# Low parts of the weight chunks: from GpSimd and VectorE in turn to VectorE alone outside the heads

### What is the reference?

```python
def block(x):                       # x: (4, 512, 1024) float32
    n = layernorm(x)
    q, k, v = (n @ W.T + b for W, b in ((Wq, bq), (Wk, bk), (Wv, bv)))   # 1024 x 1024 each
    att = softmax(causal(q @ k.T / sqrt(32)))                            # per head, 32 heads
    x = x + (att @ v) @ Wo.T + bo
    n = layernorm(x)
    code = sum(((qweight[p] >> shift) & 1) << p for p in range(4))       # one 4-bit code per weight
    w_l = take_along_axis(lut4, code, axis=1)                            # 1024 x 1024, 16 entries per row
    # w_h: the same with 8 bits and lut8; a token takes it where its norm is over 64
    y = where(norm(n) > 64, n @ w_h.T, n @ w_l.T) + bias
    return x + y
```

### What was edited?

All low parts of chunks 2 to 11 (the values, and the first chunks of the second group of queries and keys) and of chunks 27 to 39 (the output projection from its fourth chunk on, and the last layer) are made by VectorE. GpSimd keeps chunks 0 and 1, and of chunks 12 to 26 the even ones. On VectorE one low part now stands behind every three lookup operations of the value stage, where one stood behind every six; the low parts of chunks 27 to 29 stand ahead of their slot's lookup operations and not behind them; in the last layer four low parts are put between the steps of the layer norm and the others. GpSimd's adds of the last bias (the loop at its end) have no low parts ahead of them any more.

```diff
@@ -129,7 +129,7 @@
 
 def by_vector(n):
 
-    return n >= RING and n % 2 == 1
+    return V_CHUNK <= n < SLOT_CHUNK - 2 or n >= WO_CHUNK + RING or n > V_CHUNK and n % 2 == 1
 
 
 def lows_before(n):
@@ -565,7 +565,6 @@
                 for t in range(OWN):
                     pool.memset(max_cols[i][:, t, ROW_MASK + t:ROW_MASK + t + 1].bitcast(F32), 1.0)\
                         .then_inc(max_cols_set, 1)
-            split_lo(pool, 2)
             for n in range(3, SLOT_CHUNK):
                 if n == SLOT_CHUNK - 1:
                     negative(0)
@@ -588,13 +587,9 @@
                     t = (s - HEADS) // 2 + OWN
                     pool.wait_ge(late_loaded, (OWN + 2) * 16)
                     pool.tensor_tensor(x1[t], x1[t], bo_all, ALU.add).then_inc(x_bias_done, 1)
-            for n in range(WO_CHUNK + 2 * RING, CHUNKS):
-                if n in (F_CHUNK, F_CHUNK + 2):
-                    t = (n - F_CHUNK) // 2
-                    pool.wait_ge(stats_done, TILES + t + 1)
-                    rstd(ln_mv[:, t:t + 1, 1], [ln_rs[:, i, t:t + 1] for i in range(4)])
-                if not by_vector(n):
-                    split_lo(pool, n)
+            for t in range(OWN):
+                pool.wait_ge(stats_done, TILES + t + 1)
+                rstd(ln_mv[:, t:t + 1, 1], [ln_rs[:, i, t:t + 1] for i in range(4)])
             for t in range(OWN):
 
                 pool.wait_ge(xn_done, TILES + t + 1)
@@ -898,10 +893,11 @@
                 .then_inc(tables_done, 1)
             dve.wait_ge(tables_done, 6)
             qk_lo_part(0, Q)
-            look_up(2)
+            split_lo(dve, V_CHUNK)
+            look_up(1)
             qk_lo_part(0, K)
-            for n in range(RING, SLOT_CHUNK - 2, 2):
-                look_up(LOOKS_BEFORE_LOW * (n - RING + 2) // 2)
+            for n in range(RING, SLOT_CHUNK - 2):
+                look_up(LOOKS_BEFORE_LOW * (n - V_CHUNK) // 2)
                 split_lo(dve, n)
             look_up(DQ_BEFORE - 1)
             qk_lo_part(1, Q)
@@ -935,9 +931,11 @@
                         dve.scalar_tensor_tensor(attT_lo[:, index, :], tr_ps[:, 0:QN], bias[:, V, index:index + 1],
                                                  attT_hi[:, index, :].bitcast(F32), ALU.add, ALU.subtract)\
                             .then_inc(tr_free, 1)
+                n = chunk_of_slot(s - 1)
+                if n is not None and by_vector(n) and s > HEADS:
+                    split_lo(dve, n)
                 look_up(dq_until(s))
-                n = chunk_of_slot(s - 1)
-                if n is not None and by_vector(n):
+                if n is not None and by_vector(n) and s < HEADS:
                     split_lo(dve, n)
                 for g, m in qk_parts_of_slot(s):
                     qk_lo_part(g, m)
@@ -971,22 +969,26 @@
                                       x1T_hi[cols].bitcast(F32), ALU.subtract).then_inc(x_lo_done, 1)
 
             x1_statistics(0)
+            split_lo(dve, F_CHUNK)
             x1_normalize(0)
             x1_statistics(1)
             x1_lo(0)
             split_lo(dve, F_CHUNK + 1)
             x1_normalize(1)
+            split_lo(dve, F_CHUNK + 2)
             x1_lo(1)
             split_lo(dve, F_CHUNK + RING)
 
             dve.wait_ge(squares_done, OWN)
             dve.tensor_scalar(chosen, norm_sq[:, :], THRESHOLD_SQ, None, ALU.is_gt)
             dve.tensor_tensor(worst, norm_sq[:, 0:1], norm_sq[:, 1:2], ALU.max).then_inc(worst_done, 1)
+            split_lo(dve, F_CHUNK + RING + 1)
             split_lo(dve, F_CHUNK + RING + 2)
             dve.wait_ge(worst_turned, 1)
             dve.tensor_reduce(worst_all, banks[2][0:1, 0:P], AXIS.X, ALU.max).then_inc(worst_done, 1)
             dve.wait_ge(worst_done, 2)
             dve.tensor_scalar(flag, worst_all, THRESHOLD_SQ, None, ALU.is_gt).then_inc(flag_done, 1)
+            split_lo(dve, F_CHUNK + RING + 3)
             split_lo(dve, F_CHUNK + RING + 4)
             for t in range(OWN):
                 dve.wait_ge(x1_kept, t + 1)
```

### What does the profiler show before the change?

How to read it: one execution, slowest core, us unless ns; L and a number is a source line. 1 busy time by engine, 2 the same in 40 slices (tenths; PEclk the granted TensorE clock), 3 DMA queues, 4 the chain that set the end, 5 groups by cost and what they waited for, 6 DMA issues and landing times.

```text
span 336.4 us, 4466 instructions; the slowest of 8 cores (329.0 to 336.4 us)
## 1 busy us (share of the span) xinstructions
PE 273.0 (81%) x1593; PEld 212.1 (63%) x1593; DVE 240.1 (71%) x290; ACT 167.1 (50%) x249; POOL 166.9 (50%) x177
## 2 busy tenths in 40 slices
PE   0289595998998999999798798978787876939983
PEld 0279374786776777777676577755564654727862
DVE  1869948578899378876859479978864489386451
ACT  1225543453753587655856658396436442243510
POOL 3664833474735727445556445645457062044380
PEclk9999989799999999999999999996989678896999
DMA  7730073440523527146152551725892000000003
GB/s 187 213 125 27 38 190 84 127 133 0 159 101 90 175 57 180 40 105 171 28 127 113 132 144 33 169 76 131 179 279 107 0 0 1 2 0 0 2 20 111
DMA packets 16386, 32.42 MB, mean 96 GB/s; under 512 B 7652, under 2 KB 7652, under 8 KB 16360
## 3 DMA queue, kind: packets, MB, share of 16 engines
q1 hardware_dynamic: 16360, 32.08, 34.6%
HBM read 21.59 MB, written 1.05 MB: 67 GB/s over the span
## 4 chain that ended last, share of the span: by engine, by line
PE 33%; DVE 14%; ACT 8%; POOL 7%; issue 6%; DVEq 0%; POOLq 0%
PE k_ps L1077 6%; PE pv_ps L1126 5%; PE score_ps L1213 5%; DVE look L807 3%; PE st_ps L1109 3%; POOL look L519 2%; PE q_ps L1077 2%; PE q_ps L1213 2%; DVE ffn_w L807 2%; PE k_ps L1213 2%; POOL max_cols L532 2%; ACT look L640 2%; PE tr_ps L1154 2%; DVE row_max L793 2%; DVE w_lo L375 2%
## 5 line engine op out<-in xcount | busy, mean ns | idle before, releaser
L519 POOL TENSOR_SCALAR look<-low_bit,lut_diff,lut 128x1024 f32<-128x1024 f32 x30 | 49.5, 1654 | 39.0 <-DVE look L807 29.0
L807 DVE COPY_PREDICATED look<-masks,look 128x1024 int32<-128x1024 uint16 x32 | 47.0, 1470 | 15.8 <-POOL look L519 10.0
L532 POOL TENSOR_SCALAR max_cols<-row_max 128x2 fp32r<-128x2 f32 x32 | 28.2, 881 | 59.0 <-DVE row_max L793 59.0
L375 POOL TENSOR_TENSOR w_lo<-w_raw,w_hi 128x1024 fp32r<-128x1024 f32 x16 | 41.1, 2568 | 19.4 <-ACT w_hi L614 19.4
L807 DVE COPY_PREDICATED ffn_w<-masks,look 128x1024 int32<-128x1024 uint16 x24 | 44.2, 1843 | 5.1 <-ACT ffn_w L640 3.8
L614 ACT ACTIVATE w_hi<-w_raw 128x1024 fp32r<-128x1024 f32 x29 | 30.8, 1064 | 30.3 <-DMA w_raw<-w_chunks 28.4
L640 ACT ACTIVATE look<-low_bit,lut,lut_diff 128x1024 f32<-128x1024 f32 x22 | 27.1, 1236 | 4.5 <-DVE ffn_w L807 4.3
L714 ACT ACTIVATE probs<-st_ps 128x512 f32<-128x512 f32 x32 | 19.1, 598 | 20.0 <-PE st_ps L1112 19.2
L792 DVE TENSOR_REDUCE row_max<-score_ps 128x1 f32<-128x256 f32 x32 | 13.5, 422 | 21.4 <-PE score_ps L1098 21.2
L1077 PE MATMUL k_ps<-xT_hi,w_hi 128*128 128x512 f32 (+1 forms) x72 | 28.7, 399 | 0.0
L1126 PE MATMUL pv_ps<-probs,values 128*33 128x256 f32 (+1 forms) x256 | 27.7, 366 | 1.0 <-ACT probs L715 1.0
(11 more groups left out here) (198 smaller groups left out, 698.0 us busy)
## 6 DMA issues: line engine op xcount, KB each, us to landing
w_raw<-w_chunks SPq DMA_DIRECT2D x29, 512.0 KB, 4.5
stack<-qk_parts SPq DMA_DIRECT2D x96, 96.0 KB, 2.1
ffn_w<-x SPq DMA_DIRECT2D x4, 512.0 KB, 8.7
late<-w_chunks SPq DMA_DIRECT2D x3, 512.0 KB, 13.9
late<-x SPq DMA_DIRECT2D x2, 512.0 KB, 5.9
out<-values SPq DMA_DIRECT2D x4, 256.0 KB, 3.0
words<-qweight SPq DMA_DIRECT2D x8, 64.0 KB, 3.2
late<-bo SPq DMA_DIRECT2D x1, 512.0 KB, 9.5
```

Of the source, the lines that this page charges most:

```text
L375: eng.tensor_tensor(lo, raw, hi, ALU.subtract).then_inc(w_lo_done[by_vector(n)], 1)
L519: pool.tensor_scalar(look_buffer(o, LEAF_TO[j]).bitcast(F32), low_bit[:, :], lut_diff[:, o, j:j + 1], lut[:, o, 2 * j:2 * j + 1], ALU.mult ...
L532: pool.tensor_scalar(hi, row_max[par][:, :], -1.0, None, ALU.mult).then_inc(neg_max_hi, 1)
L807: dve.copy_predicated(dst, masks[plane][:, :], src).then_inc(dq_done, 1)
```

### How long did it take before?

| what | value |
|---|---|
| time, median of 3 runs | 339.89 us (339.63 to 340.62) |
| profiled execution: its own time / span of its slowest core | 338.15 us / 336.4 us |
| spans of the eight cores | 329.0 to 336.4 us |
| busy, TensorE matmul (PE) | 273.0 us (81%) |
| busy, VectorE (DVE) | 240.1 us (71%) |
| busy, ScalarE (ACT) | 167.1 us (50%) |
| busy, GpSimd (POOL) | 166.9 us (50%) |
| low parts (L375) of chunks 0 to 28 on GpSimd | 16, mean 2568 ns, 41.1 us |
| low parts (L375) of chunks 0 to 28 on VectorE | 13, mean 1550 ns, 20.2 us |
| PE busy between 40 and 60 us | 14.18 of 20 us |
| PE busy between 270 and 310 us | 28.6 of 40 us |

### What was predicted before the run?

The prediction took TensorE's waits for low parts in three places as the bound: 8 us at the start of the heads, 4 us at their end and 2 us in the last layer, 14 us in sum, giving 326 us, between 318 and 334.

### Faster or slower?

The edit saved 3.4% of the run time.

The kernel takes 328.72 us (median of 4 runs, 328.23 to 329.74) against 339.85 us before in the same comparison: a ratio of 0.9661, 95% interval 0.9631 to 0.969, 11.1 us. In a few executions cores of one die show a lower granted clock (0.79 to 0.87) and the time is some per cent longer; all times and ratios here are of the others. The profiled execution took 328.78 us, 9.4 us less than the one of before.

The account below looks back on a forecast made before the run.

Parts of the forecast that it names:

- TensorE's waits in the value stage go away: Value stage: TensorE waited 10.0 us for three of VectorE's low parts, which the change was to bring earlier.
- The heads start 8 us earlier: Start of the heads: expected 8 us earlier, somewhat less than TensorE's 10.0 us of waiting.
- About six additional low parts, 7 us, fit into VectorE's waits: Value stage: VectorE gets about six more subtractions, 1.21 us each when alone, 7 us in all, fitting into its waits.
- Odd low parts three lookups earlier are worth something: Value stage: each odd low part stands three lookup operations earlier in VectorE's list; no size of its own was given.
- The heads stay as they are: Heads: they themselves stay as they are, with no gain counted inside them.
- 4 us in the output projection: End of the heads, output projection: 2.1 us for the last lookup, 2 us for other lookups and waits.
- 2 us in the last layer: Last layer: second normalization (3.22 us) and last low part (3.08 us) shrink towards 1.2 us; 2 us after TensorE's hiding.
- The way to a slower time, in which loads and high parts set the pace: Value chunks: loads and ScalarE set the pace, VectorE waits for high parts, heads start 3 us later; 343 us, slower 0.06.

### Why was the prediction near, and which of its steps failed?

The kernel went from 339.85 to 328.72 us where 326 us was predicted, with a range of 318 to 334. The main cause of the gain is that GpSimd's low parts no longer stretch VectorE's instructions. VectorE's list up to the first row maximum, with which the heads start, took 12.1 us longer than its instructions take with GpSimd idle (the stretch), and 5.2 us longer after the change. With GpSimd's low parts of four value chunks merely cut to 64 of 1024 columns in the kernel before, the stretch was 2.1 us, the first row maximum came 7.3 us earlier and the kernel took 332.76 us instead of 339.51.

At the end of the heads it is the same list and the same cause. The low part that the output projection waits for (chunk 29) came 7.3 us sooner in the core whose rows were read: 3.2 us because the heads ended earlier there, the rest is about what two of the last three lookups lost, 2.1 us each. The low part itself moved ahead of one lookup and behind one more low part, and these nearly cancel (1.30 and 1.15 us). No run took engine and place apart there, but the cores show what the stretch is worth. Four kernels with the old lists there (the one before, and three with edits of the value stage only) give 32 cores. In 27 of them two of the last three lookups are stretched (3.3 to 3.5 us instead of 1.3), and the low part begins 16.0 to 16.2 us after the end of the heads; in the other five only one is stretched, and it begins 14.0 us after. With the change none is stretched, and it begins 11.7 to 12.0 us after.

- **TensorE's waits in the value stage go away: right.** It waited 10.0 us for VectorE's low parts and waits 1.4 us now; the stage ends 7.5 us earlier in the median core.
- **The heads start 8 us earlier: mis-sized, 3.3 us in the median core, 6.1 us in the one whose rows were read.** The term was taken from TensorE's waits. But the first row maximum hangs on VectorE's list, and not on the end of the value stage. Behind the last low part of the stage stand 10.9 us of lookups and leaves, which begin only when that low part has got its high part. Putting each low part three lookups later moved the end of the value stage by 3.9 us and the first row maximum by 0.8 us. With GpSimd's low parts cut to 64 columns the stage ended at 83.50 us, later than with the change (80.94), and the first row maximum came earlier (89.47 us, 93.44 with the change).
- **About six additional low parts, 7 us, fit into VectorE's waits: wrong.** They are five, about 6 us. VectorE's undisturbed work from the end of the first key projection on, with four of the five in it, grew by about 5 us, and its idle time fell by 2.3 us only. The list got shorter because about 7 us of stretch went. The prediction did name GpSimd's low parts as being in VectorE's way, but its size for this stage came from TensorE's waits.
- **Odd low parts three lookups earlier are worth something: not in the time.** With the new places but the even chunks still on GpSimd, the value stage ended 4.1 us earlier and the first row maximum came at 96.90 us (96.78 before). With the even chunks on VectorE and the odd ones at their old places, in the value stage alone, the kernel was 1.15% faster; with the new places too, 1.25%.
- **The heads stay as they are: right in the median.** Their start and their end moved by 3.3 and 3.5 us. In single cores they do not stay: in the one whose rows were read the start came 6.1 us earlier and the end 3.2 us.
- **4 us in the output projection: right, 3.8 us.** It was counted as 2.1 us for the last lookup and 2 us for the other lookups and the waits. The second part is another 2.1 us of stretch, in one of the two lookups ahead of the last.
- **2 us in the last layer: the sum right (2.2 us), one term wrong.** The last low part did shrink, to 2.34 us for two. The second normalization did not: 3.20 us, as 3.22 before, because GpSimd's add of the last bias, which had stood behind its low parts at 321.33 us, moved up to 295.82 us, right beside it. The first normalization took 1.18 us instead of 3.18, which the prediction had not counted. In the median core 0.9 us were won up to the start of the second normalization and 1.1 us behind it; what each of these instructions gave was not tested alone.
- **The way to a slower time, in which loads and high parts set the pace:** VectorE did wait for high parts, 5.5 us that were not there before, and three more lookups stand behind the last low part. That much of it came true, and between the end of the value stage and the first row maximum 4.2 of the 7.5 us were lost again. The heads did not start later, as that way needed.

With the value stage alone changed the kernel is 1.25% faster, with the end alone 1.67%; multiplied, 2.9%, where the whole change has 3.4%. The time is that of the slowest core, and it fell by 11.1 us where the median core fell by 9.5 us; the cores of one execution lie 5 us apart (7 us before), and what spreads them was not looked into. So it is partly luck that the total came within 3 us: against the 14 us of the prediction's sum stand 9.5 us in the median core, and no step of it forecast that the slowest core would gain more.

The standing still can be read from one pair of rows of the kernel before: a GpSimd low part from 67.66 to 71.48 us, beside it a VectorE lookup from 69.29 to 72.67 us. VectorE ends 1.19 us after GpSimd, a little less than a lookup's undisturbed 1.3 us, as if it began when GpSimd was done. It is no single case: in the eight cores of that kernel 53 lookups of over 2.5 us lie beside a GpSimd low part, and each ends 1.15 to 1.23 us after it. The Trainium skill, "SBUF — State Buffer", section "Who interferes with whom", says that "a DVE instruction with two SBUF inputs contends with a GpSimd instruction that reads SBUF", and the section "Summary: rules for kernel authors" of that page says that the second of the two to issue is blocked until the first is finished. By that rule the lookup would end about one undisturbed lookup after GpSimd; the trace agrees, with 1.19 us. The Trainium skill, "GPSIMD Engine Reference", section "4.1 Engine selection", puts elementwise work with two inputs on VectorE, with GpSimd about twice as slow. The trace agrees: 2339 ns on GpSimd and 1202 ns on VectorE for the quickest low part of a chunk from HBM in the kernel before.

### What carries over to other kernels?

Work that is given to GpSimd is not free for VectorE: count its duration on GpSimd also as time that VectorE may stand still. Here a low part cost VectorE 1.2 us when it did it itself and up to 2.1 us of standing still when GpSimd did it. And before a wait of TensorE is written down as the gain, look at which engine's list the next stage begins with: here the value stage ended 7.5 us earlier and the next stage began only 3.3 us earlier.

### What was not expected of the hardware?

That the waiting goes both ways: a low part of 64 columns, a sixteenth of the work, still spanned 1.76 us on GpSimd (62.80 to 64.56 us), longer than the lookup that VectorE had beside it (63.05 to 64.41 us, undisturbed), as if it had waited for that lookup's end. The 32 low parts of this kind in the eight cores spanned 0.33 to 2.05 us, and each ended 0.14 to 0.19 us after the end of a VectorE instruction. In this row GpSimd's span begins 0.25 us ahead of the lookup's, so the starts in a profile do not tell which of the two goes first. And that the stretch is so large a part of a busy engine's time: 12.1 us of the 52.8 us that VectorE was shown busy in front of the heads were not work. A busy share does not tell work from standing still; the spread of one operation's duration, 1202 to 3369 ns for the low part on VectorE, does.
